# Inverting the last unit's softmax sums by logarithm, exponential and a Newton step, and preparing layer 1's feature matrix later

### Which function is being tuned?

```python
# x: (8, 256, 32, 32); per image 1024 tokens of 256 channels; 8 heads of 32
def _L0_conv_ref(x, gn_w, gn_b, qkv_w, qkv_b, proj_w, proj_b):
    xn = _group_norm(xf, gn_w, gn_b)
    qkv = jnp.einsum('oc,bct->bot', qkv_w, xn) + qkv_b[None, :, None]
    ...
    weight = jnp.einsum('bct,bcs->bts', q * scale, k * scale)
    weight = jax.nn.softmax(weight.astype(jnp.float32), axis=-1)
    h = jnp.einsum('bts,bcs->bct', weight, v)
    h = jnp.einsum('oc,bct->bot', proj_w, h.reshape(b, c, T)) + proj_b[None, :, None]
    return (xf + h).reshape(b, c, *spatial)
...
x = _L0_conv_ref(x, ...)                   # softmax attention
t = _to_tokens(x)
t = t + _L1_attn_ref(_ln_t(t), ...)        # attention by exponential features
t = t + _L1_ffn_ref(_ln_t(t), ...)         # Sinkhorn routing, 8 experts
```

### What was edited?

The last unit's sums are no longer inverted by `reciprocal`. ScalarE takes the logarithm of bank 7, then the exponential of its negative, into `guess` (the last two token tiles of `t_tok`), ahead of its copy of bank 6. VectorE makes a Newton step of two operations from that guess and multiplies the copied values in a third. The other three units keep `reciprocal`. In the front, VectorE's `prepare()` (the low and high parts of layer 1's feature matrix, and `head_bf`) moves from ahead of image 0's statistics to behind the low parts of its normalised x; only its two `memset`s stay ahead. `SAFE_LENGTH` becomes 30 in place of 50 over the scale. Some semaphores are merged.

```diff
-SAFE_LENGTH = 50.0 / QK_SCALE
-MAIN_STEPS = 40
+SAFE_LENGTH = 30.0 / QK_SCALE
+MAIN_STEPS = 41
...
+        guess = t_tok[:, TT - 2:TT, :].rearrange("p t c -> p (t c)")
...
-                pe.wait_ge(w1_ready, 1)
+                pe.wait_ge(w1_ready, 2)
...
-                act.wait_ge(tiny_ready, 1)
+                act.wait_ge(gates_padded, 2)
...
                     if n % SLOTS == 1 and n > SLOTS:
                         take_values(n // SLOTS - 1)
+
+                act.wait_ge(stored, it * STORES + STORES)
+                act.wait_ge(den_mm, it * UNITS + UNITS)
+                act.activation(guess, ps[:, 7, :], ACT.Ln).then_inc(guess_ln, 1)
+                act.wait_ge(guess_ln, it + 1)
+                act.activation(guess, guess, ACT.Exp, scale=-1.0).then_inc(guess_inv, 1)
                 take_values(UNITS - 1)
...
             def prepare():
 
-                dve.memset(pk_hi[:].bitcast(F32), 0.0)
-                dve.memset(pk_lo[:].bitcast(F32), 0.0)
                 dve.wait_ge(early_in, 2 * 16)
                 dve.tensor_copy(head_bf[:], head)
...
             def front(ia):
-                prepare()
+                dve.memset(pk_hi[:].bitcast(F32), 0.0)
+                dve.memset(pk_lo[:].bitcast(F32), 0.0)
                 group_statistics(ia)
                 group_distances(ia)
                 group_variances(ia)
...
                 for kc in range(KC):
                     split_xn(ia, kc)
+                prepare()
                 for j in range(2 * HG):
...
-                dve.tensor_copy(w1_hi[:], w1_in).then_inc(w1_step, 1)
-                dve.wait_ge(w1_step, 1)
+                dve.tensor_copy(w1_hi[:], w1_in).then_inc(w1_ready, 1)
+                dve.wait_ge(w1_ready, 1)
...
+            def invert_last(it):
+
+                dve.wait_ge(guess_inv, it + 1)
+                main.add(dve.tensor_tensor(rec[:], ps[:, 7, :], guess, ALU.mult))
+                main.settle(it)
+                main.add(dve.scalar_tensor_tensor(rec[:], rec[:], 2.0, guess, ALU.subtract, ALU.mult))
+                main.settle(it)
+                h = h_sb[:, HG - 1, HALF:T]
+                dve.wait_ge(pv_copied, it * UNITS + UNITS)
+                dve.scalar_tensor_tensor(h, h, -1.0, rec[:], ALU.mult, ALU.mult).then_inc(h_done, 1)
...
-                invert(it, UNITS - 1)
-                outputs(it, UNITS - 1)
+                invert_last(it)
                 half_statistics(0)
```

More of the change, by code:

```diff
@@ L209, in images @@
         w1_ready = sem("w1_ready")
-        w1_step = sem("w1_step")
         x_in = sem("x_in")
         x_again = sem("x_again")
-        x_turn = sem("x_turn")
+        waits_passed = sem("waits_passed")
         w0_rounded = sem("w0_rounded")
@@ L218, in images @@
         ones_row = sem("ones_row")
-        tiny_ready = sem("tiny_ready")
         gates_padded = sem("gates_padded")
@@ L247, in images @@
         no_max_ready = sem("no_max_ready")
-        no_max_seen = sem("no_max_seen")
         max_q = sem("max_q")
@@ L262, in images @@
         den_mm = sem("den_mm")
+        guess_ln = sem("guess_ln")
+        guess_inv = sem("guess_inv")
         pv_copied = sem("pv_copied")
@@ L283, in images @@
         qf_mm = sem("qf_mm")
-        q_stack_free = sem("q_stack_free")
         qf_done = sem("qf_done")
@@ L327, in for_residual @@
                 pool.wait_ge(v_mm[0], it * 4 + 4)
-                pool.sem_inc(x_turn, 1)
+                pool.sem_inc(waits_passed, 1)
                 pool.wait_ge(gate_done, it + 1)
@@ L336, in row_of_maxima @@
                 pool.wait_ge(no_max_ready, it + 1)
-                pool.sem_inc(no_max_seen, 1)
+                pool.sem_inc(waits_passed, 1)
                 skip = pool.value_load(no_max[0:1, 0:1], min_val=0, max_val=1)
@@ L400, in back @@
                     sp.wait_ge(qf_mm, it * 2 * H + 2 * H)
-                    sp.sem_inc(q_stack_free, 1)
+                    sp.sem_inc(waits_passed, 1)
                     for j in (1, 2, 3):
@@ L609, in begin @@
                 pe.wait_ge(no_max_ready, it + 1)
-                pe.sem_inc(no_max_seen, 1)
+                pe.sem_inc(waits_passed, 1)
                 skip = pe.value_load(no_max[0:1, 0:1], min_val=0, max_val=1)
@@ L989, in _ @@
             dve.memset(gw_sb[:], 0.0).then_inc(gates_padded, 1)
-            dve.memset(tiny[:], 1e-6).then_inc(tiny_ready, 1)
+            dve.memset(tiny[:], 1e-6).then_inc(gates_padded, 1)
             dve.sem_inc(stored, STORES)
@@ L1154, in maxima @@
                 dve.wait_ge(no_max_ready, ia + 1)
-                dve.sem_inc(no_max_seen, 1)
+                dve.sem_inc(waits_passed, 1)
                 skip = dve.value_load(no_max[0:1, 0:1], min_val=0, max_val=1)
```

### What did one profiled run look like?

How to read it: one execution, slowest core, us unless ns; L and a number is a source line. 1 busy time by engine, 2 the same in 40 slices (tenths; PEclk the granted TensorE clock), 3 DMA queues, 4 the chain that set the end, 5 groups by cost and what they waited for, 6 DMA issues and landing times. The chain is left out here.

```text
span 1588.8 us, 23841 instructions
## 1 busy us (share of the span) xinstructions
PE 1343.9 (85%) x9155; PEld 764.5 (48%) x9155; DVE 1182.2 (74%) x1959; ACT 945.6 (60%) x1275; POOL 62.8 (4%) x69
## 2 busy tenths in 40 slices
PE   4999999899989999899989998999999999711233
PEld 3436653476337633764366535663476337301223
DVE  5698669966987689867986798679876985467712
ACT  3684768566855687568847684768566865302112
POOL 2000000000000000000000000000000000000351
PEclk9999999999999999999999999999999999755568
DMA  4501470057003620454024601570047103120249
GB/s 139 140 1 53 105 190 1 28 117 177 27 28 80 152 89 1 108 115 126 1 76 100 172 1 33 115 196 6 28 105 175 41 1 81 53 72 0 63 93 379
DMA packets 64821, 137.85 MB, mean 87 GB/s; under 512 B 13104, under 2 KB 34352, under 8 KB 64704
## 3 DMA queue, kind: packets, MB, share of 16 engines
q1 hardware_dynamic: 56000, 108.19, 27.0%
q0 software_dynamic: 8704, 28.09, 5.5%
HBM read 33.97 MB, written 26.77 MB: 38 GB/s over the span
## 5 line engine op out<-in xcount | busy, mean ns | idle before, releaser
L845 ACT ACTIVATE probs<-ps 128x1024 f32<-128x1024 f32 x512 | 492.7, 1033 | 63.7 <-PE ps L539 59.2
L1239 DVE TENSOR_TENSOR dacc<-dacc,probs 128x1024 f32<-128x1024 f32 x320 | 368.6, 1220 | 0.0
L539 PE MATMUL ps<-q_st,k_st 97*128 97x512 f32 x1024 | 314.2, 427 | 16.8 <-issue 8.5
L539 PEld LDWEIGHTS ps<-q_st,k_st 97*128 97x128 f32 x1024 | 171.0, 188 | 238.1 <-ACT probs L845 169.9
L573 PE MATMUL ps<-probs,v_sb 128*32 128x512 f32 x2048 | 272.2, 603 | 0.0
L1208 DVE RECIPROCAL rec<-ps 128x512 f32<-128x512 f32 x32 | 107.4, 3358 | 54.1 <-PE ps L553 54.1
L573 PEld LDWEIGHTS ps<-probs,v_sb 128*32 128x32 f32 x2048 | 44.0, 108 | 100.7 <-issue 81.6
L831 ACT ACTIVATE v_sb<-ps 128x512 f32<-128x512 f32 x64 | 38.1, 596 | 83.0 <-PE ps L441 82.4
L433 PE MATMUL ps<-xn_hi,w_hi 128*128 128x512 f32 x256 | 82.8, 405 | 5.3 <-ACT xn_hi L857 5.1
L956 ACT ACTIVATE probs<-ps 128x512 f32<-128x512 f32 x128 | 69.0, 594 | 23.5 <-PE ps L738 23.3
L579 PE MATMUL ps<-h_sb,wp_sb 128*128 128x512 f32 x128 | 66.2, 654 | 18.5 <-DVE h_sb L1215 18.5
(11 more groups left out here) (225 smaller groups left out, 2038.1 us busy)
## 6 DMA issues: line engine op xcount, KB each, us to landing
q_st<-hi SPq DMA_DIRECT2D x256, 128.0 KB, 2.4
k_st<-hi SPq DMA_DIRECT2D x128, 128.0 KB, 2.3
q_st<-lo SPq DMA_DIRECT2D x128, 128.0 KB, 2.4
k_st<-lo SPq DMA_DIRECT2D x64, 128.0 KB, 2.3
t_sb<-in_x POOLq DMA_DIRECT2D x8, 1024.0 KB, 5.2
t_rows<-t_tok SPq DMA_DIRECT2D x8, 1024.0 KB, 4.9
ln_rows<-t_sb SPq DMA_DIRECT2D x8, 1024.0 KB, 7.4
out<-t_out SPq DMA_DIRECT2D x16, 512.0 KB, 12.9
```

What stands on the lines that cost most here:

```text
L539: mm = pe.matmul(ps[:, 2 * (n % BANKS) + i, :], k_st[0:STACK + 1, h, kt * P:kt * P + P], q_st[0:STACK + 1, h, half * HALF:half * HALF + HA ...
L845: act.activation(probs[:, n % RING, :], two_banks(2 * (n % BANKS)), ACT.Exp, scale=QK_SCALE).then_inc(exp_done, 1)
L1239: ins = dve.tensor_tensor(acc, acc, probs[:, n % RING, :], ALU.add)
```

### How fast was the old version?

| | |
|---|---|
| time, median of 3 runs | 1593.3 us (1593.27 to 1594.64) |
| time of the profiled execution | 1590.59 us |
| its span | 1588.8 us |
| mean granted TensorE clock | 0.939 |
| TensorE busy | 1343.9 us (85%) |
| VectorE busy | 1182.2 us (74%) |
| ScalarE busy | 945.6 us (60%) |
| all reciprocals of the softmax sums | 32, 107.4 us |

### Did it help?

Change in run time: -0.72%.

The change makes the kernel faster: 1581.7 us median (1579.0 to 1586.5) against 1593.8 (1591.9 to 1594.8), a ratio of 0.9928 with a 95% interval of 0.9913 to 0.9943. That is 11.5 us by the ratio, 9.1 to 13.9 by its interval.

What follows compares the result with a forecast made beforehand. The prediction took TensorE to stand still behind VectorE in two places: 4.5 us from eight images' last units plus 5 us from the front make 9.5 us, giving 1583.8 us, range 1580.5 to 1588.5.

Steps and rivals of the forecast that it cites:

- An image's last unit: End of each image's last unit: new chain 3.52 us against 4.09, about 0.55 us gained per image, 4.5 us over eight.
- The front: Before image 0's statistics: without `prepare()` ahead, group norm 5.5 us earlier, 0.6 us given back, about 5 us gained once.
- the weights' rounding on ScalarE: In the front: statistics could end near 8 us, but this rounding ends only at 10.33, limiting the group norm's gain.
- What the preparation gives back: First low-part split, now behind `prepare()`: it waited 2.10 us for input, preparation needs about 2.7, so 0.6 us lost.
- The weaker miss: In the front: the stacking transfers absorb the gain, leaving 1588 us; no separate chance given.
- The tighter length bound: If a query or key exceeded it, 64 row maxima per image add some 600 us, about 2200 us; unlikely, slower 0.03.

### Why was the prediction right, and what it had wrong?

**The direction and the size held; the cause is VectorE's work in two places that TensorE waited for.** The prediction was 9.5 us less, 1583.8 us; 1581.7 us was measured, a ratio of 0.9928 (0.9913 to 0.9943), that is 11.5 us less. In the two traces 9.67 us lie where the change acts: 4.90 us ahead of the first reciprocal, 4.77 us spread over eight images. Each part tried alone is faster than the kernel before: the Newton step alone took 0.9975 (0.9959 to 0.9991) of its time, the moved preparation alone 0.9972 (0.9956 to 0.9988) and, repeated, 0.9955 (0.9939 to 0.9972). The merged semaphores and the new length bound stayed in both of these kernels and are worth nothing that shows: with the preparation put back the first reciprocal started at 70.97 us, against 70.80 before, and with the reciprocal put back the periods were 167.50 to 167.71 us, against 167.51 to 167.61.

**An image's last unit: right.** The prediction took the new chain from layer 1, where logarithm, exponential and three VectorE operations last 3.52 us, and set it against 4.09 us of reciprocal and multiplication: about 0.55 us an image. The new chain takes 3.44 us, TensorE's wait ahead of the projection fell from 2.31 to 1.73 us, and the mean period of an image from 167.55 to 166.96 us. What separates 3.44 from 3.52 is the logarithm, 0.60 us here and 0.69 in layer 1. The saving is 0.6 us and not the 3.36 us of the reciprocal, since VectorE still makes three operations of 0.69 us and ScalarE 1.26 us ahead of them, all one behind the other.

**TensorE's clock at that point is not what pays.** In the kernel before, the eight projection matmuls behind the last unit took 5.2 to 5.4 us in three images and 3.70 in five; with the change all eight images had 3.70. It looks like a second gain and is none. Over the four profiles that keep the reciprocal there, the periods that begin with a slow projection are 167.58 us in the mean (16 of them) and the others 167.56 (12 of them), because a fast projection ends ahead of VectorE's normalised tokens: at the last image TensorE waits 1.32 us for them behind the fast projection of the changed kernel, and not at all behind the slow one of the kernel before. The slow projections did become rare: 17 of 32 with the reciprocal there, after a wait of 2.31 us, and 2 of 24 in the three profiles with the Newton step, after a wait of 1.73 us. Why was not settled, and it costs the kernel nothing.

**The front: 5 us foreseen, 4.90 measured, but not for the reasons given.** The group norm was to come 5.5 us earlier; TensorE's first projection moved from 22.42 to 16.93 us, 5.49. The prediction let the weights' rounding on ScalarE, done at 10.33 us before, set that bound. That step was wrong. In the changed kernel the weights landed later and the rounding ended at 12.11 us, and the logarithm for the group norm started at 12.02, just behind the end of the VectorE instruction it needs (11.96). A second profile of the same kernel shows more clearly what it waited for:

```profile
9.21 0.17 DVE L1093 TENSOR_SCALAR small<-small 128x2 f32<-128x2 f32 x1
```

```profile
12.43 0.20 ACT L813 ACTIVATE small<-small 128x2 f32<-128x2 f32 x1 [1.11 <-DVE small L1124]
```

ScalarE had then been idle for 1.11 us, until VectorE was done. What set the time was VectorE's own chain. The prediction took the image to have landed at about 5 us; its second half landed at 6.3. Then a `tensor_scalar` of 128x2 elements, started at 7.83, took 1.12 us, because GpSimd's `memset` of a row, 6.92 us long, ran until 8.92; in the second profile, where it started at 9.21, it took 0.17. So that the group norm moved by just the 5.5 us foreseen is partly luck: the second half of the image landed at 7.3 to 7.9 us in the other three profiles with the moved preparation, and there the first projection moved by 5.44, 5.08 and 4.85 us.

The same `memset` had held the preparation before: with the row written by a transfer instead, its first large cast took 0.22 us and not 2.38. This agrees with the Trainium skill, "SBUF — State Buffer", section "Who interferes with whom": a cast or a `tensor_scalar` of VectorE can use the pair of ports that GpSimd also needs, and whichever engine issues first keeps the pair for its whole instruction while the other is blocked; `tensor_reduce` does not contend. Here the `tensor_reduce` just ahead, with the `memset` running, took 0.16 us.

**What the preparation gives back: right at its place.** It was to delay by 0.6 us the first split of queries and keys into a high and a low part, which stands behind it. The first projection moved by 5.49 us and that split by 4.84, so 0.65 us. Most of the delay was made up again: the first transfer that stacks keys was issued 5.0 us earlier (24.68 for 29.69 us).

**The weaker miss, that these stacking transfers absorb the gain, did not come.** Image 0's first reciprocal came 4.8 to 4.9 us earlier in both profiles of the changed kernel, by two ways. Before, and in the second profile, TensorE waited in the first unit for the last stacked queries, until 66.05 and 61.23 us, and the reciprocal started 4.75 us later in both:

```profile
61.23 0.70 PE L538 MATMUL ps<-q_st,k_st 97*128 97x512 f32 x2 [2.06 <-DMA q_st<-lo]
```

In the first profile TensorE did not wait there. It had run at half clock (granted 0.50) from 44 to 50 us and came just as late by its own work. That the two ways agree to 0.1 us is luck: with the moved preparation alone the reciprocal came at 65.78 us in one profile and at 69.31 in the other.

**The 2.4 us behind the two places, in the traces, are no effect of the change that can be shown.** They lie in the last image's layer 1 (1.69 us) and in the routing (0.74 us). The stretch from the last image's projection to the load of the gates took 88.0 us before and 86.3 after, but 88.9 in a second profile of the changed kernel, and 86.3 to 92.1 over seven profiles of five programs that do the same work there. In the two profiles farthest apart the same 162 matmuls ran at a mean granted clock of 0.83 and 0.62, between full clock (2.4 GHz) and half (1.2 GHz). In this stretch TensorE is idle between small pieces of work: it was busy for 38.6 of 52.1 us in one and 30.6 of 46.3 in the other. Why the clock falls in one run and stays in the next was not settled. Nor is it settled whether the medians, 11.5 us lower and 11.8 in the repetition, hold some 2 us more than the 9.7 us of the two places: the lower ends of their intervals are 9.1 and 8.6 us.

**The tighter length bound: right.** No row maxima were computed: the periods became shorter by 0.6 us, where some 75 us an image had been reckoned for them.

### To carry to other kernels

A slow single instruction on a path is worth only what is left when its replacement stands there in full: take the replacement's whole chain, waits included, from a place where the kernel already has it. Look at what the program's first microseconds wait for in each engine's order; work that has its input late or its user late should stand behind the chain that everything else waits for. Before a few microseconds between two traces are put down to a change, cut both at the same marks and ask of a repeated profile whether the remainder comes back.

### What did the hardware show?

A `memset` of one partition by 8192 elements held GpSimd for 6.92 us, and with it VectorE instructions that touch none of its data: a `tensor_scalar` of 128x2 elements took 1.12 us instead of 0.17, a cast 2.38 instead of 0.22. Not every instruction was held: while it ran, two statistics of 128x512 took 1.29 us, where four took 2.47 after its end, and a `tensor_reduce` took 0.16.

A wait of 2.7 us for a transfer was followed by full clock in one profile and by a mean granted clock of 0.59 over the next 8 us in another, at the same point of the program, which cost 3 us. Between the last image's projection and the load of the gates the same work varied by 5.8 us. So a single profile of this kernel can hide or double a term of several us, while the periods of an image differ by 0.1 to 0.3 us within a profile, and by 0.6 in one.
